# A recurrence with a feed-forward network behind it: chunks of 128 rows, one unit a step

### What is the reference?

```python
def _derivative(q, p, drive, coupling, bias):
    dq = q - q ** 3 / 3.0 - p + drive + jnp.tanh(q) @ coupling.T + bias
    dp = EPSILON * (q + ALPHA - BETA * p)
    return (dq, dp)
# _rk4_step: four derivatives a step, then a clip; scanned over T = 256 steps, q kept
def _L0_ffn_ref(input, ...):          # HIDDEN 512, INTER 2048
    x = fwht(x * SU_ug) / SCALE       # rotation: a Walsh-Hadamard transform
    x_up = x @ W_up.T * (Wscale_ug[:INTER] * SCALE)
    x_gate = x @ W_gate.T * (Wscale_ug[INTER:] * SCALE)
    x = fwht(jax.nn.silu(x_gate) * x_up * SU_dp) / SCALE
    return x @ W_down.T * (Wscale_dp * SCALE)
x = x + _L0_ffn_ref(_L0_cond_ref(cond_2048, cond_2048, x, ...), ...)
```

### Which lines change?

A chunk has 128 rows (16 steps), and each step carries one unit of 128 rows: 24 gate and up matmuls of 128 columns and 3 down matmuls of 512. The rotation of a chunk is made in two parts of 64 rows, one behind 16 stages with two matmuls each, the other behind 8 stages with four each. Silu, product and the copies work on 128 columns once a step. The FFN output of a chunk is added to the residual in eight pieces, one a step, and the two output banks in PSUM alternate by chunk. Of the removed lines the diff below shows only the constants; the functions that they stood in are printed above.

```diff
-BODY_STEPS = 2
-SLOTS = 4 * BODY_STEPS
-ROWS = 256
-RT = ROWS // P
+STAGES = 4
+ROWS = 128
 CHUNK_STEPS = ROWS // B
 CHUNKS = T // CHUNK_STEPS
-BODIES = CHUNK_STEPS // BODY_STEPS
-assert BODIES == IT
-DOWN = [(4, 0, 0), (5, 0, 1), (5, 1, 0), (6, 1, 1), (6, 0, 2), (7, 1, 2)]
-GU_SHARE = [4, 4, 4, 5, 3, 1, 1, 2]
-GU_SHARE_HAD = [5, 5, 2, 0, 4, 3, 3, 2]
-assert sum(GU_SHARE) == sum(GU_SHARE_HAD) == 2 * 3 * KT
+UNITS = CHUNKS * IT
+assert CHUNK_STEPS == IT
+PART_STEPS = CHUNK_STEPS // 2
+PART_ROWS = ROWS // 2
+PART_FROM = [(PART_STEPS + 1, 0), (2 * PART_STEPS, 3)]
+PART_SHARE = [2, 4]
+PART_MMS = 2 * KT * KT
+PART_SLOTS = [PART_MMS // share for share in PART_SHARE]
+XHI_AT = [PART_STEPS + 5, 2 * PART_STEPS + 2]
+GATE_LAG = CHUNK_STEPS + 3
+HID_LAG = GATE_LAG + 1
+DOWN_LAG = GATE_LAG + 2
+Y_FROM = DOWN_LAG + IT
+Y_PARTS = 8
+GU_SHARE = [5, 5, 9, 5]
+GU_ORDER = [(kt, x) for x in (0, 1) for kt in range(KT)] + [(kt, 2) for kt in range(KT)]
+assert sum(GU_SHARE) == 2 * len(GU_ORDER)
...
+        def ps_part(part):
+            at = part * KT * PART_ROWS
+            return ps_had[:, at:at + KT * PART_ROWS].rearrange("p (o r) -> p o r", o=KT)
...
+        def run_bodies(body, idle=None):
+            for n in range(T):
+                body(n, True)
             if idle:
                 idle()
...
+            for n in range(T, UNITS + DOWN_LAG + 1):
+                body(n, False)
+        def unit(n, lag):
+            g = n - lag
+            return g if 0 <= g < UNITS else None
+        def in_chunk(n, at):
+            c, rest = divmod(n - at, CHUNK_STEPS)
+            return c if rest == 0 and 0 <= c < CHUNKS else None
...
+            for c in range(CHUNKS):
+                rows = slice(c * ROWS, (c + 1) * ROWS)
+                if c:
+                    sp.wait_ge(y_ready, Y_PARTS * c)
+                sp.dma_start(x_res[:, :], x_rows[rows, :]).then_inc(x_in, 16)
+                sp.wait_ge(y_ready, Y_PARTS * (c + 1))
+                sp.dma_start(out[rows, :], y_sb[:, :]).then_inc(out_done, 16)
...
+            def ffn(n, s):
+                g = unit(n, HID_LAG)
+                if g is not None and s == 2:
+                    act.wait_ge(hid_ready, g + 1)
+                    if g:
+                        act.wait_ge(hidhi_used, g)
                     act.activation(hid_hi[:, :], hid[:, :], ACT.Copy).then_inc(hidhi_ready, 1)
...
+                g = unit(n, GATE_LAG)
+                if g is not None and s == 3:
+                    act.wait_ge(gate_done, g + 1)
+                    if g:
+                        act.wait_ge(hid_ready, g)
                     act.activation(sil[:, :], ps_gate[:, 0:ROWS], ACT.Silu,
...
+                                   scale=gscale[:, g % IT:g % IT + 1]).then_inc(sil_ready, 1)
+                if s == 3 and n % 2 == 0 and n < 2 * IT:
+                    i = n // 2
+                    tile = slice(i * N, (i + 1) * N)
                     act.activation(wd_hi[:, tile], raw[:, tile], ACT.Identity,
...
+                                   scale=dscale[:, i:i + 1]).then_inc(wd_hi_split, 1)
+                for part in range(2):
+                    c = in_chunk(n, XHI_AT[part])
+                    if c is not None and s == 3:
+                        act.wait_ge(had_done, 2 * c + part + 1)
+                        if c > 1 and part == 0:
+                            act.wait_ge(up_done, IT * (c - 1))
+                        act.activation(xh_hi[:, c % 2, :, part * PART_ROWS:(part + 1) * PART_ROWS],
+                                       ps_part(part), ACT.Copy).then_inc(xhi_ready, 1)
...
+            def rotate(c, part, first, count):
+                at = (c * CHUNK_STEPS + part * PART_STEPS + 2) * 2 * SW
+                base = q_parts[:, at:at + PART_STEPS * 2 * SW].rearrange(
+                    "p (t a k b) -> p t a k b", a=2, k=KT, b=B)
+                if first == 0:
+                    pe.wait_ge(qlo_ready, c * CHUNK_STEPS + (part + 1) * PART_STEPS + 1)
+                    if c or part:
+                        pe.wait_ge(xlo_ready, 3 * c + 2 * part)
+                for m in range(first, first + count):
+                    o, kt, a = m // (2 * KT), m // 2 % KT, m % 2
+                    sign = bin(o & kt).count("1") % 2
+                    last = pe.matmul(ps_part(part)[:, o, :].rearrange("p (t b) -> p t b", b=B),
+                                     (had_m if sign else had_p)[:, kt, :], base[:, :, a, kt, :],
+                                     start=(m == 0), stop=(m == PART_MMS - 1),
+                                     skip_group_check=True)
+                if first + count == PART_MMS:
+                    last.then_inc(had_done, 1)
+            def gate_up(g, s, recur):
+                c, i = divmod(g, IT)
+                for m in range(sum(GU_SHARE[:s]), sum(GU_SHARE[:s + 1])):
+                    side, (kt, x) = m // 12, GU_ORDER[m % 12]
+                    a, b = ((0, 0), (1, 0), (0, 1))[x]
+                    w = ((wg_hi, wg_lo), (wu_hi, wu_lo))[side][a]
+                    bank, ready = ((ps_gate, gate_done), (ps_up, up_done))[side]
+                    if g and not recur:
+                        if m == 0:
+                            pe.wait_ge(sil_ready, g)
+                        if m == 12:
+                            pe.wait_ge(hid_ready, g)
+                    if i == 0 and m == 0:
+                        pe.wait_ge(xhi_ready, 2 * (c + 1))
+                    if i == 0 and m == 2 * KT:
+                        pe.wait_ge(xlo_ready, 3 * (c + 1))
+                    last = pe.matmul(bank[:, 0:ROWS],
+                                     w[:, kt * INTER + i * P:kt * INTER + (i + 1) * P],
+                                     (xh_hi, xh_lo)[b][:, c % 2, kt, :],
+                                     start=(m % 12 == 0), stop=(m % 12 == 11))
+                    if m % 12 == 11:
+                        last.then_inc(ready, 1)
...
+            def down(g, x):
+                c, i = divmod(g, IT)
                 if x == 0:
...
+                    pe.wait_ge(hidhi_ready, g + 1)
+                    if g == 0:
+                        pe.wait_ge(wd_lo_split, 2)
+                    if c < 1:
+                        pe.wait_ge(wd_lo_split, 2 * (i + 1))
+                    if i == 0 and c > 1:
+                        pe.wait_ge(y_ready, Y_PARTS * (c - 1))
+                if x == 2:
+                    pe.wait_ge(hidlo_ready, g + 1)
+                last = pe.matmul(ps_y[c % 2][:, :], (hid_hi, hid_hi, hid_lo)[x][:, :],
+                                 (wd_hi, wd_lo, wd_hi)[x][:, i * N:(i + 1) * N],
+                                 start=(i == 0 and x == 0), stop=(i == IT - 1 and x == 2),
+                                 skip_group_check=True)
+                if x:
+                    last.then_inc((hidhi_used, down_done)[x - 1], 1)
+            def ffn(n, s, recur):
+                for part in range(2):
+                    c, slot = divmod(STAGES * n + s - STAGES * PART_FROM[part][0] - PART_FROM[part][1],
+                                     STAGES * CHUNK_STEPS)
+                    if 0 <= c < CHUNKS and slot < PART_SLOTS[part]:
+                        rotate(c, part, slot * PART_SHARE[part], PART_SHARE[part])
+                g = unit(n, GATE_LAG)
+                if g is not None:
+                    gate_up(g, s, recur)
+                g = unit(n, HID_LAG)
+                if g is not None and s == 3:
+                    down(g, 0)
+                g = unit(n, DOWN_LAG)
+                if g is not None and s < 2:
+                    down(g, s + 1)
...
+            def rotated_low(c, part, o, count):
+                rows = slice(part * PART_ROWS, (part + 1) * PART_ROWS)
+                dve.wait_ge(xhi_ready, 2 * c + part + 1)
+                dve.tensor_tensor(xh_lo[:, c % 2, o:o + count, rows],
+                                  ps_part(part)[:, o:o + count, :],
+                                  xh_hi[:, c % 2, o:o + count, rows],
                                   ALU.subtract).then_inc(xlo_ready, 1)
...
+            def hidden(g, recur):
                 if not recur:
...
+                    if g:
+                        dve.wait_ge(hidlo_ready, g)
+                    dve.wait_ge(sil_ready, g + 1)
+                    dve.wait_ge(up_done, g + 1)
+                dve.scalar_tensor_tensor(out=hid[:, :], in0=ps_up[:, 0:ROWS],
+                                         scalar=uscale[:, g % IT:g % IT + 1], in1=sil[:, :],
+                                         op0=ALU.mult, op1=ALU.mult).then_inc(hid_ready, 1)
+            def hidden_low(g, recur):
+                dve.wait_ge(hidhi_ready, g + 1)
+                if g and not recur:
+                    dve.wait_ge(down_done, g)
+                dve.tensor_tensor(hid_lo[:, :], hid[:, :], hid_hi[:, :],
                                   ALU.subtract).then_inc(hidlo_ready, 1)
...
+            def output(c, part):
```

(160 more changed lines are left out.)

69 lines of the change are left out of this document (1 added, 68 removed).

### Where does the old version spend its time?

How to read it: one execution, slowest core, us unless ns; L and a number is a source line. 1 busy time by engine, 2 the same in 40 slices (tenths; PEclk the granted TensorE clock), 3 DMA queues, 4 the chain that set the end, 5 groups by cost and what they waited for, 6 DMA issues and landing times.

```text
span 1660.6 us, 95166 instructions
## 1 busy us (share of the span) xinstructions
PE 1477.4 (89%) x36904; PEld 1202.5 (72%) x36904; DVE 1280.5 (77%) x7292; ACT 1166.7 (70%) x8490; POOL 507.3 (31%) x1545
## 2 busy tenths in 40 slices
PE   0045777799999999999999999999999999999998
PEld 0015666688887888878887888788887888788876
DVE  6988777778887888788878888788878887788832
ACT  2306777677787777778777877777877787787721
POOL 0542333233332333233323333233323333333300
PEclk9995555599999999999999999999999999999999
DMA  8200000000000000000000000000000000000000
GB/s 333 114 0 3 4 4 4 3 4 4 4 4 29 4 5 4 4 29 5 4 4 29 5 4 5 19 14 4 5 3 30 4 5 3 30 4 4 5 27 13
DMA packets 9176, 32.46 MB, mean 20 GB/s; under 512 B 658, under 2 KB 914, under 8 KB 7571
## 3 DMA queue, kind: packets, MB, share of 16 engines
q1 hardware_dynamic: 8722, 26.39, 4.2%
HBM read 22.20 MB, written 4.19 MB: 16 GB/s over the span
## 4 chain that ended last, share of the span: by engine, by line
PE 80%; DVE 12%; ACT 4%; issue 2%; DMA 1%; DVEq 0%; SPq 0%; ACTq 0%
PE rec L467 48%; PE ps_up L542 10%; PE ps_y L563 10%; PE ps_gate L542 9%; ACT t_parts L367 3%; DVE r L751 2%; DVE peak L609 1%; PE ps_had L508 1%; DMA h<-in_hadamard 1%; DVE rec L732 1%; DVE wd_buf L642 1%; DVE raw L642 1%; PE ps_up L508 1%; DVE t_parts L681 1%; ACT t_full L370 1%
## 5 line engine op out<-in xcount | busy, mean ns | idle before, releaser
L467 PEld LDWEIGHTS rec<-t_parts,c_lo 128*128 128x128 f16 x16384 | 496.8, 97 | 288.3 <-ACT t_parts L367 262.5
L367 ACT ACTIVATE t_parts<-r 128x16 f16<-128x16 f32 x2048 | 424.5, 207 | 369.0 <-DVE r L751 304.9
L467 PE MATMUL rec<-t_parts,c_lo 128*128 128x32 f16 x16384 | 586.1, 179 | 72.5 <-ACT t_parts L367 71.6
L467 PE MATMUL rec<-t_parts,c_hi 128*128 128x32 f16 x16384 | 586.3, 178 | 2.2 <-DVE t_parts L681 1.0
L751 DVE TENSOR_REDUCE r<-rec 128x16 f32<-128x64 f32 x2048 | 427.5, 223 | 119.1 <-PE rec L467 98.7
L467 PEld LDWEIGHTS rec<-t_parts,c_hi 128*128 128x128 f16 x16384 | 501.0, 97 | 4.3 <-DVE t_parts L681 4.3
L681 DVE TENSOR_TENSOR t_parts<-t_full,t_parts 128x16 f16<-128x16 f32 x2048 | 359.8, 176 | 149.3 <-ACT t_full L370 147.4
L370 ACT ACTIVATE t_full<-r 128x16 f32<-128x16 f32 x2048 | 407.4, 199 | 0.0
L875 POOL TENSOR_TENSOR p_terms<-p_terms,track 128x96 f32<-128x96 f32 x256 | 99.1, 387 | 308.7 <-ACT p_terms L382 308.7
L563 PE MATMUL ps_y<-wd_buf,hid_hi 128*128 128x512 f16 x512 | 171.6, 378 | 1.8 <-ACT hid_hi L405 1.0
L881 POOL TENSOR_TENSOR r_rest<-p_terms,r_terms 128x96 f32<-128x96 f32 x256 | 99.0, 387 | 223.3 <-ACT r_terms L386 212.2
(11 more groups left out here) (95 smaller groups left out, 1945.0 us busy)
## 6 DMA issues: line engine op xcount, KB each, us to landing
track<-in_w_up SPq DMA_DIRECT2D x1, 4096.0 KB, 15.1
wd_buf<-in_w_gate SPq DMA_DIRECT2D x1, 4096.0 KB, 23.0
raw<-in_w_down SPq DMA_DIRECT2D x1, 4096.0 KB, 27.5
track<-in_x_state SPq DMA_DIRECT2D x1, 4096.0 KB, 12.4
x_res<-in_x_rows SPq DMA_DIRECT2D x8, 512.0 KB, 3.6
out_rows<-y_sb SPq DMA_DIRECT2D x8, 512.0 KB, 2.9
raw<-in_coupling SPq DMA_DIRECT2D x1, 1024.0 KB, 5.5
h<-in_hadamard SPq DMA_DIRECT2D x1, 64.0 KB, 14.8
```

The costliest lines, as they stand in the source:

```text
L367: act.activation(t_parts[:, i % 2, 2 * x:2 * x + 2, 0, :], half(r[:, i, :], x).rearrange("p (k b) -> p k b", b=B), ACT.Tanh, scale=AQ[i] / ...
L467: done = pe.matmul(wide[h][:, 0:copies, 0:moving, o:o + B], w[:, kt, a * P:(a + 1) * P], src.broadcast_to((P, copies, moving, B)), start=( ...
```

### How fast was the old version?

| | before |
|---|---|
| time, median (lowest to highest) | 1663.34 us (1663.09 to 1663.48) |
| profiled execution, its time / its span | 1662.4 / 1660.6 us |
| TensorE busy | 1477.4 us (89%) |
| VectorE busy | 1280.5 us (77%) |
| ScalarE busy | 1166.7 us (70%) |
| GpSimd busy | 507.3 us (31%) |
| matmuls | 36904 |
| chain that ended last | PE 80%, DVE 12%, ACT 4% |

### What was predicted before the run?

TensorE was taken as nearly the limit inside the recurrence and as working alone on lagging FFN units behind it. From 1663 us, 32 for the end and 5 for the steady part were subtracted: 1626 us, range 1610 to 1643.

### Did it help?

Run time went down by 4.2%.

| | before | after |
|---|---|---|
| time, median (lowest to highest) | 1663.21 us (1662.93 to 1663.48) | 1592.63 us (1592.41 to 1593.35) |
| ratio after / before, 95% interval | | 0.9576 (0.956 to 0.9593) |
| profiled execution's span | 1660.6 us | 1590.8 us |
| recurrence, from the clip of step 2 to the last one (255 steps) | 139.02 to 1582.08, 1443.1 us | 138.56 to 1546.64, 1408.1 us |
| behind the last clip | 78.5 us | 44.1 us |

The kernel is 70.6 us faster. Step times here are the distances between the starts of VectorE's clip (`r_clip`), which stands once in every step. The profile thus divides the gain in two nearly equal parts: 35.0 us inside the recurrence and 34.4 us behind it. The usual step has hardly changed; the mean has, so a few long steps have gone.

The account below looks back on a forecast made before the run.

Parts of the forecast that it names:

- The end behind the recurrence: After the last recurrence step, TensorE alone on lagging FFN units: 70 us before, 38 us after, 32 us less.
- Thirteen more steps with FFN work: Inside the recurrence, 13 more steps carry FFN work: nearly free, 5.68 us a step without it, 5.63 with it.
- ScalarE's surplus: Silu and copy each step, 0.2 us more a step; if before the next tanh, 47 us, about 1673 us; slower 0.05.
- The steady part: Recurrence steps with equal TensorE columns: even fillers and no rotation stop against more activations, 0 to 12 us gain, 5 likely.
- the prediction's own row: TensorE in the recurrence before: last FFN matmul, started at 903.54, ends just where the weight load awaiting the tanh goes ahead.

### Why was the prediction wrong?

**The main cause.** The measured gain of 70.6 us has two halves. Behind the recurrence the kernel now has 44.1 us instead of 78.5, because the FFN runs 19 steps behind the states and not 32: with rotation and FFN put 13 steps later again, the kernel took 1620.5 us instead of 1592.6, 27.9 us more, of which 27.1 lie behind the last clip. The last chunk's smaller rotation makes another 2.6 of the 34.4 us. Inside the recurrence 35.0 us were won, and about 29 of them in the few steps that held the rotation as one lump of 32 matmuls of 256 columns (9.2 us such a step, where 5.45 is usual). That it is the standing together that costs is shown in the kernel after: with each part of the rotation put back into one stage, the columns unchanged, it took 1612.5 us, 19.9 more, and with these lumps directly ahead of ScalarE's copy 1622.7 us, 30.1 more. The rest of the inner gain, 6.4 us, lies in the steps with the output adds; with these adds cut to an eighth of their columns the kernel before became 6.2 us faster, 5.0 of it in the recurrence.

**The end behind the recurrence: right.** The prediction said that 70 us of lone FFN work would become 38, from the number of units that are left and 1.96 us for each. Measured: 1.99 us a unit, 19.2 units by the 518 matmuls of the FFN behind the last clip, and 34.4 us less in all, where 32 were said. Its count for the kernel before was a little off: of the 536 matmuls 32 are the last chunk's rotation, so that its 70 us held 16.8 units and not 17.9. That did no harm, since the 70 us were read and not worked out. The rotation stands there in both kernels, 32 matmuls 0.109 us apart (3.5 us) before and 32 about 0.03 us apart (0.9 us) after; the remaining difference was not taken apart.

**Thirteen more steps with FFN work cost nothing: right.** Steps 20 to 32 took 73.7 us before, without FFN work, and 74.1 us after, with it; the kernel with the later FFN had the same recurrence within 0.7 us. The clock did rise earlier, to 1.00 for good at about 245 us instead of after 318, and it is part of the result: these steps without FFN work ran at about half clock.

**ScalarE's surplus as the way to a slower kernel: did not come.** The surplus was sized well (0.21 us a step), but the median step stayed at 5.45 us. ScalarE has room for it: it waits for the reduce for 201 us in all even after the change.

**The steady part: the step that failed.** The prediction said "0 to 12 us of gain here, 5 likely" for the even shares and for a rotation that "no longer stops one stage". 35.0 us were measured; of the 33 us by which the whole forecast was too high, 30 are this term. The argument behind the small number was that the columns on TensorE stay equal and that TensorE is nearly the limit. Both are true of the usual step, but they don't make the term small. In a usual stage of 1.36 us the product's first matmul began 0.05 us later than TensorE could have begun it, since the chain reduce, tanh sets its start; the prediction's own row had the weight load wait 0.20 us for the tanh (and the last FFN matmul, started at 903.54, ends by that row at 903.92, not where the load goes ahead, at 903.72). Little as this is, it is there 128 times in a chunk of 256 rows, by estimate 6.4 us, more than the 3.5 us of the rotation. Spread over many stages the rotation falls into this idle time, of which 0.015 us a stage are left after: with two of its matmuls in a stage the step stays at 5.45 us, with four it takes 5.67. As one lump it has the idle time of one stage only and is on the path with nearly its whole length.

The rotation's cost before was there to be read: 9.2 us for a step that usually takes 5.45, and 6.0 for the next, so 4.3 us for each chunk of 256 rows, and 0.85 and 0.47 us more in the two steps with the output adds. The mean of 32 steps, 5.63 us, from which the prediction worked, hides that the usual step is 5.45. Of the 4.3 us, 3.5 are the matmuls' own time and about 0.4 the second copy, which delays the next tanh. The even shares gave at most 0.03 us a step (the median is 5.47 us before, 5.45 after).

**What stays open.** Each of these sizes was measured by itself, in one kernel or the other, and they need not add up exactly; the lumps put back into the kernel after are 31 of 64 columns a matmul, those of the kernel before seven of 256. The single add of 512 columns in the kernel after lengthens its step by 0.3 us without a longer recurrence; the reason wasn't found. A kernel before with its rotation spread, and nothing else changed, was not measured.

### What carries over to other kernels?

Where a chain over several engines sets the pace, look at the single steps and not at their mean: the difference between the usual and the mean step (5.45 against 5.65 us here) is what lumps of side work cost, and much of it can be won back by spreading them over the idle time of many stages, small as it is in each (0.05 us of 1.36 here). Keep on each engine every operation of the side work that waits for another engine far enough behind what it waits for, since it stops the tanh or the reduce behind it; one stage of distance was enough here. Side work that lags behind a chain should lag as little as its data allow: each unit left for the end costs its full time (1.99 us here), each unit within cost nothing here, against steps without one at the lower clock.

### What did the runs show of the hardware?

A short idle time can cost more than itself, but does not always. In the kernel before with 24 of 32 rotation matmuls left out, TensorE ran at 2.4 GHz for more than 150 us, had a stage with few matmuls and then stood idle for 1.08 to 1.09 us. In four chunks it was granted 0.51 to 0.57 of its clock in the 3.3 us behind, and the next step took 1.2 to 1.3 us longer; in two chunks with the same idle time the clock stayed at 1.00. Why is open. In the kernel before itself, with the full rotation ahead of an idle time of 0.78 us, the clock did not fall in any of these six chunks. Less work on TensorE made the chunk faster by less than the work that was taken away.

Weight loads added nothing to matmuls of 128 columns at full clock: a unit behind the recurrence, 24 of 128 and three of 512 columns, each with its own weights, takes 1.99 us. Its matmuls start 0.056 us and 0.21 to 0.22 us apart, and 24 x 0.056 + 3 x 0.215 us leaves nothing over.
